# A graph layer with experts on Trainium2: five chunks of 5, 6, 5, 4 and 5 node tiles in place of four of 6, 7, 7 and 5

### Which function is being tuned?

```python
xn = _layernorm(x, axis=-1)
# gnn: msgs = edge_weight[:, None] * xn[src]; agg = segment_sum(msgs, dst)
#      relu(((1 + eps) * xn + agg) @ w1 + b1) @ w2 + b2
# mix: linear attention over all nodes, 8 heads of 32
x = x + _L0_gnn_ref(xn, src, dst, edge_weight, ...) + _L0_mix_ref(xn[None], ...)[0]
# ffn: each node goes to 2 of 8 experts (256 -> 512 -> 256, exact gelu), weighed by a softmax of its two logits
x = x + _L0_ffn_ref(_layernorm(x, axis=-1)[None], ...)[0]
return x
```

### What was edited?

```diff
--- before.py
+++ after.py
@@ -17,7 +17,7 @@
 KC = D // P
 TP = 125
 NT = N // TP
-BLOCKS = (6, 7, 7, 5)
+BLOCKS = (5, 6, 5, 4, 5)
 NB = len(BLOCKS)
 TILE0 = [sum(BLOCKS[:b]) for b in range(NB + 1)]
 BT = max(BLOCKS)
```

### Where does the old version spend its time?

The page is one execution under the profiler, slowest core; times in us unless marked ns, Lnnn a source line. Parts: engine busy times, 40 slices in busy tenths (PEclk is TensorE's granted clock), DMA queues, the critical chain, the costliest instruction groups (busy, mean ns, idle before and its releaser), DMA issues.

```text
span 826.1 us, 12616 instructions
## 1 busy us (share of the span) xinstructions
PE 585.6 (71%) x3330; PEld 453.4 (55%) x3330; DVE 355.8 (43%) x1269; ACT 170.0 (21%) x467; POOL 505.7 (61%) x557
## 2 busy tenths in 40 slices
PE   1946758757750679688757997798769778679970
PEld 1833436524520458566545775566548676569950
DVE  5685355424531234436613434345522154725222
ACT  1341100001100212323111222123112333313220
POOL 2157777777777777777777777777773720523004
PEclk9967969969665689997886999797899998969995
DMA  8699365333334766754348867654377742669723
GB/s 223 211 353 370 109 230 184 103 107 104 107 100 116 255 214 208 231 179 138 112 117 278 270 191 222 200 158 118 93 242 231 226 129 84 179 224 282 245 65 101
DMA packets 91957, 150.94 MB, mean 183 GB/s; under 512 B 18163, under 2 KB 57129, under 8 KB 91746
## 3 DMA queue, kind: packets, MB, share of 16 engines
q0 software_dynamic: 28768, 67.57, 27.7%
q1 hardware_dynamic: 51346, 71.52, 27.2%
q10 hardware_dynamic: 11760, 10.87, 4.1%
HBM read 116.60 MB, written 33.25 MB: 181 GB/s over the span
## 4 chain that ended last, share of the span: by engine, by line
POOL 44%; PE 25%; issue 17%; DVE 6%; DMA 5%; ACT 1%; SPq 1%; ACTq 1%; DVEq 0%; POOLq 0%
POOL ring L708 21%; POOL xnT L708 17%; PE bank L1490 8%; PE bank L1502 7%; POOL place_rows L735 6%; PE bank L1358 2%; PE bank L1254 2%; DMA ring<-in_edge_weight 2%; PE bank L1398 1%; DMA shared<-in_W 1%; PE bank L1406 1%; PE bank L1478 1%; DMA ring<-xn_rows,srct 1%; DVE xnT L975 1%; DMA ring<-y_rows,backi 1%
## 5 line engine op out<-in xcount | busy, mean ns | idle before, releaser
L708 POOL DMA_INDIRECT ring<-xn_rows,srct x224 | 212.0, 946 | 105.5 <-issue 67.6
L708 POOL DMA_INDIRECT xnT<-xn_rows,srct x192 | 181.9, 948 | 58.5 <-issue 58.5
L996 DVE TENSOR_SCALAR onehot<-iotaP,rel,wt 128x64 f32<-128x64 f32 x416 | 100.5, 341 | 166.6 <-PE bank L1358 166.4
L1490 PE MATMUL bank<-xfTe,shared 128*128 128x128 f32 x1056 | 140.8, 291 | 17.9 <-DVE xfTe L1183 11.7
L1490 PEld LDWEIGHTS bank<-xfTe,shared 128*128 128x128 f32 x1056 | 136.9, 206 | 23.8 <-DVE xfTe L1183 14.1
L1502 PE MATMUL bank<-w2e,hT 128*128 x528 | 136.1, 404 | 16.0 <-ACT hT L877 7.4
L877 ACT ACTIVATE hT<-bank,b1T 128x128 f32<-128x128 f32 x312 | 89.0, 368 | 185.8 <-PE bank L1490 178.2
L1358 PE MATMUL bank<-ring,onehot 128*64 128x256 f32 x448 | 76.0, 498 | 68.8 <-DMA ring<-xn_rows,srct 51.6
L1502 PEld LDWEIGHTS bank<-w2e,hT 128*128 128x128 f32 x528 | 101.1, 202 | 33.2 <-issue 20.8
L1183 DVE TENSOR_SCALAR xfTe<-bank,gammaT,betaT 128x128 f32<-128x128 f32 x156 | 56.8, 405 | 100.3 <-PE bank L1478 95.3
L1358 PEld LDWEIGHTS bank<-ring,onehot 128*64 128x64 f32 x448 | 39.4, 174 | 97.4 <-DMA ring<-xn_rows,srct 57.3
(11 more groups left out here) (168 smaller groups left out, 515.3 us busy)
## 6 DMA issues: line engine op xcount, KB each, us to landing
shared<-in_W SPq DMA_DIRECT2D x66, 512.0 KB, 5.2
ue<-place_rows SPq DMA_DIRECT2D x78, 128.0 KB, 3.9
y_rows<-ye ACTq DMA_DIRECT2D x78, 128.0 KB
place_rows<-zeros SPq DMA_DIRECT2D x2, 2688.0 KB, 23.2
w2e<-in_W SPq DMA_DIRECT2D x1, 4096.0 KB, 18.3
ring<-xn_rows,srct POOLq DMA_INDIRECT x224
xnT<-xn_rows,srct POOLq DMA_INDIRECT x192
out<-xres SPq DMA_DIRECT2D x25, 112.0 KB
```

The lines of the kernel that those rows point to most:

```text
L708: pool.indirect_dma_start(out=msg_at(r * RT + j), out_offset=None, in_=xn_rows, in_offset=bass.IndirectOffsetOnAxis(ap=at(j), axis=0)).the ...
L996: ins = dve.tensor_scalar(onehot[:, k % 2 * RT + j, :], iotaP[0:LANES, 0:W], rel_flat[:, bass.ds(t + j, 1)], wt[:, bass.ds(t + j, 1)], ALU ...
L1490: ins = pe.matmul(bank[1 + k % 2][:, m * P:(m + 1) * P], w1s[:, k % S4, c, m * P:(m + 1) * P], xfTe[:, k % 2, c, :], start=(c == 0), stop= ...
```

### How long did it take before?

| | |
|---|---|
| Time, median of 3 runs | 829.75 us (828.48 to 831.29) |
| Profiled execution, its time and span | 827.9 us, 826.1 us |
| TensorE busy (matmuls) | 585.6 us, 71% of the span |
| GpSimd busy | 505.7 us, 61% |
| VectorE, ScalarE busy | 355.8 us, 170.0 us |
| Chain that ended last, by engine | POOL 44%; PE 25%; issue 17%; DVE 6%; DMA 5% |
| Mean granted TensorE clock | 0.851 of full speed |

### Faster or slower?

Run time went up by 1.0%.

The five-chunk kernel takes 839.65 us (median of 4, 836.87 to 841.49) against 830.49 us of the kernel before (median of 4, its runs beside these included): ratio 1.0105, 95% interval 1.007 to 1.014. It is slower by about 9 us.

A forecast was written before the change was run, and what follows sets the result against it. GpSimd's gathers were to set the pace up to the last rounds, with TensorE then falling 16 + 19 us behind; less 9 and 8 us back and some double-counted slack, about +11 net gave 841 us, range 816 to 860.

The forecast's parts named there:

- What bounds the kernel: Up to the last rounds GpSimd sets the pace: 416 gathers, 10 us per round of eight, counts unchanged.
- Five more computed tiles: Expert tiles on TensorE: 66 computed with four chunks, 4.3 of padding per chunk, so about 70 with a fifth.
- The cycle rule: Between chunks' scatters: GpSimd needs 118 us against TensorE's 134 in the third cycle, 105 against 124 in the fourth.
- 30 us of fixed waits: In each cycle on TensorE: some 30 us of waits for scatter, reload and routing.
- a lag of 16 + 19 us: Third and fourth cycles: TensorE falls behind; the second-last chunk scatters at about 620 us instead of 584.
- some slack that I count twice: In the net cost: an unsized deduction from one more chunk's fixed waits, leaving about +11 us.
- Nine us back from six scatters fewer: Second-last chunk: 6 scatters less return 9 us, so the last chunk starts its routing about 27 us late.
- Eight us back in the routing of the last chunk: Last chunk's routing: two computed tiles fewer between its steps return 8 us.
- From the last chunk's routing to its first tile: In the kernel before, 653 to 725 us: the routing chain governs this stretch, not the tile count.
- The strongest way to the other side: Left-over tiles mostly cover each cycle's 30 us of waits; shorter routing, scatter and tail bring 814 us; faster 0.31.

### Why was the prediction right, and which of its terms were not?

**The main cause, shown.** Cutting 25 node tiles into five chunks instead of four pads the experts' rows to 71 computed tiles instead of 66, and TensorE had little room for them. It also moves five tiles out of the tail: between the first scatter and the last chunk's start there are 52 instead of 42. With five of those tiles left out on TensorE, and the five chunks otherwise as they are, the kernel took 826.6 us instead of 839.7 (0.9953 of the kernel before instead of 1.0105). With five tiles computed twice in the four-chunk kernel it took 838.3 us (1.009). So with 66 tiles both cuts stand near the time before (830 and 827 us), and with 71 tiles both stand near 839 (838.3 and 839.7). Extra tile work alone makes the loss, and taking it away alone undoes it, although five tiles are still moved out of the tail.

**What bounds the kernel: right.** The prediction had GpSimd's gathers set the pace up to the last rounds, and its work unchanged. It was: 505.7 and 507.7 us busy. From the third chunk's scatter on it waited, as forecast, for the routing behind TensorE. With the five tiles left out those waits shrank from 11.3 and 4.1 us to 8.2 and 1.0, so they follow from TensorE's work. Gathering three rounds ahead, which fills them but puts every scatter later, made the kernel slower (847.1 us).

**Five more computed tiles: right.** About 70 was forecast from 66 by a padding of 4.3 tiles per chunk; 71 were computed.

**The cycle rule: right in kind, too long, mostly in the fourth cycle.** The prediction set a cycle between two chunks' scatters at the longer of GpSimd's rounds (118 and 105 us for the third and fourth chunk) and TensorE's rounds, tiles, routing and 30 us of fixed waits (134 and 124), and so had a lag of 16 + 19 us. (Added to the 591 us of GpSimd alone this gives 626; the prediction wrote 620.) GpSimd's waits for row numbers measured 11.3 and 4.1 us; less these, the cycles of 129.2 and 109.0 us are the 118 and 105 forecast. TensorE's busy time was right as well: 101 us in the first of them (104 forecast) and 94.0 in the second (94). Its idle time was 28 us in the first but 15 in the second, not 30: by the fourth cycle TensorE had so many tiles left over that it never waited for the scattered rows, where the cycle before had one such wait of 12.6 us. So the fourth chunk scattered at 604 us, not 620. An engine behind its work has fewer waits to add; the prediction took this up only as "some slack that I count twice", without a size.

**Nine us back from six scatters fewer: missed.** From the fourth chunk's first scatter to the last chunk's `z` took 68.0 us where it had taken 68.8. TensorE was busy for 58.5 us of it against 56.0, and GpSimd, done with its gathers, stood 14.4 us until TensorE had worked off a round, so the shorter scatter freed nothing. The last chunk's `z` came 19.3 us late, not 27.

**Eight us back in the routing of the last chunk: missed.** From its `z` to its first scatter took 46.4 us instead of 48.8, so 2.4. The prediction had counted two computed tiles fewer between the steps at their full cost of about 4 us. It was one (four instead of five), and not at its full cost.

**From the last chunk's routing to its first tile: misread.** The prediction had this stretch end at 725 us in the kernel before. The tile there is the last one of the chunk before; the last chunk's first tile started at 736.4, 34.8 us after the first scatter. In that stretch there were four computed tiles and the output stores of 13 node tiles, which stand in the DMA queue ahead of the reload of the last chunk's rows. In the five-chunk kernel those tiles are not there, the stores come behind the reload, and the stretch took 25.9 us. So 8.9 us came back here, a term that the prediction does not have.

**Where the lighter tail's gain went.** The tail (from the last chunk's first layer of the graph layer to the end) has five computed tiles fewer, 18.1 us of TensorE's work, and became 5.9 us shorter: 2.4 and 8.9 us as above, less 5.4 us from the last chunk's first tile to the end (95.2 us instead of 89.7, with 15 computed tiles in both). The four tiles behind the routing table are not what was in the way: leaving them out of the four-chunk kernel saved 3.5 to 3.8 us, not 15, as the scatters, the stores and the reload take most of that time anyway. Of the 5.4 us lost, 2.0 are shown to be the clock. With 4.5 us of TensorE's work in the 25.9 us from the last chunk's first scatter to its first tile, the granted clock there was 0.57 and in the 9.6 us behind it 0.55, near the lower level, and the first layers of the first two tiles took 3.75 and 3.74 us instead of the 1.95 at the full 2.4 GHz. In the four-chunk kernel, with 22.2 us of work in 34.8 and a granted clock of 0.80, they took 3.68 and 2.05. The third tile started 10.6 us after the first instead of 8.6. The Trainium skill, in "TensorE: Matmul & The Clock Gate", part 1, says that an idle TensorE falls to 1.2 GHz and comes back when it is busy. This case's rows agree. The other 3.4 us were not found; with tiles left out of earlier chunks of the five-chunk kernel this last stretch took 91.1 us in one trace and 95.9 in the other, though nothing in it was changed.

**The strongest way to the other side** had the waits covered by left-over tiles and a kernel of 814 us. The waits were covered, in the fourth cycle, and that is what made the forecast lag too large; but the cover is itself the backlog. Even with five tiles left out the time was 826.6.

**The sum.** The forecast was 841 us and the measured time is 839.65. The forecast's terms were a lag of 36 us, less 9 and 8, which leaves 19; it wrote 11, and no row stands behind the 8 us between. In the two traces the lag was 20.1 us, less 0.8, 2.4 and 3.5 (8.9 - 5.4) in the rest of the tail: 13.4. So the lag was forecast too large by 16 us, the two gains by 14, and the discount of 8 stood where the tail gave 3.5. The side and the cause were forecast from the profile; the closeness of the number is luck, as these errors cancel.

**What stays open.** In the five-chunk kernel four tiles left out of the tail gave 9 to 11 us (828.8), more than the 0.9 us a tile in the four-chunk tail. Three of them stand between routing steps, and the trace of that run shows 4.4 us there; the rest was not found. At 2.2 to 2.7 us each they are worth as much as the tiles left out in the middle (2.5 to 2.6). Moving five tiles ahead of the last rounds was never done by itself, without a fifth chunk; the run with 66 tiles in five chunks shows only that both together cost nothing (826.6 us).

### What carries over to other kernels?

Before a chunked pipeline is cut finer, count for every chunk the work of its own tiles against the work it is to stand beside: here 18 tiles beside 15 rounds left room for three more, about 16 beside 10 and 14 beside 9 did not fit (the counts of the single chunks are estimates, from the rows of their nodes and 4.3 tiles of padding). Count the padding of each further chunk as new work for the engine that catches up (4.3 tiles here), and do not book what is taken off the tail at its busy time, since much of it lies under scatters, stores and a reload that take their time anyway; look also at what stands ahead of a reload in its queue. Before a load in a chain is called that of a certain tile, check which tile it feeds. And read a wait as the sign of who is ahead: GpSimd's new waits at the scatters were the sign of TensorE's lag, and filling them cost time.

### What did the runs show of the hardware that was not expected?

Putting one more round of gathers (10 us of issue) ahead of each scatter delayed the first two scatters by 10 us and the next two by 8, and cost 7.5 us in the end, although it took GpSimd's waits for row numbers away before the tail. In this kernel GpSimd's in-order queue was better left to wait than filled.

The same kernel varied from 826 to 836 us over 19 executions on one chip, with granted clocks from 0.840 to 0.860, so one profiled execution can stand several us off its median, and stages of two traces are comparable only to that.
